# Gated cross-attention and expert layer: third part of the keys by subtraction on GpSimd, a third bank for scores, and a rewritten order of pieces

### Which function is being tuned?

```python
# B=32 batches, LQ=112 queries, D=256, LK=375 keys of width 128, 16 heads of 16
xn = layernorm(x)
q, k, v = xn @ Wq + bq, ctx @ Wk + bk, ctx @ Wv + bv
attn = softmax(q @ k.T / 4)                  # per head
x = x + tanh(g_xattn) * ((attn @ v) @ Wo + bo)
S = sigmoid(layernorm(x) @ Wg).T             # 8 experts, each takes its top 896 of 3584 tokens
x = x + tanh(g_ffn) * scatter_add(gate * (gelu(x2[I] @ W1 + b1) @ W2 + b2))
```

### What does the change do?

- From batch 4 on, one matmul makes a half of the keys (`keys_at_once`), and the two `negb` matmuls per batch are gone. ScalarE copies part 0 out in bf16, VectorE writes the difference of the bank and part 0 in fp32 into SBUF (`k_rest`), ScalarE copies part 1 from there, and GpSimd subtracts part 1 from it for part 2. The keys of batches 0 to 3 are made as before.
- These keys use the bank pO, in turn with the weighted values. The freed bank pK joins the two pS banks, so `scores_s` may run three maxima ahead.
- There are four P buffers instead of three, and the four quads of `weighted` stand together at the end of the step.
- All five engines get a new order of pieces in the step; the first step is m = -2, and the key stack's DMAs wait for GpSimd.

```diff
+        k_rest = [sb(f"k_rest{t}", [128, LK]) for t in range(2)]
...
-        P.append(room[:, 0:12 * LQ].rearrange("p (c n) -> p c n", c=3))
+        P += [room[:, i * 12 * LQ:(i + 1) * 12 * LQ].rearrange("p (c n) -> p c n", c=3) for i in range(2)]
...
-        FIRST, LAST, G = -1, B + 2, B // 4
+        FIRST, LAST, G = -2, B + 2, B // 4
...
+        C_PIECES = [("keys0", k_read[0], 5, EARLY_K, 1, 1 - EARLY_K), ("keys1", k_read[1], 5, EARLY_K, 1, 1 - EARLY_K), 
+                    ("weighted", o_copied, 1, 0, 1, 1)]
...
-            return pS[0] if b < EARLY_K and t == 1 else pK
+            return pO if b >= EARLY_K else pS[0] if t == 1 else pK
+
+        def s_bank(b, h):
+            return (pS[0], pS[1], pK)[(16 * b + h) % 3]
...
-            def stack_keys(b):
+            def stack_keys(b, slots):
                 for t in range(2):
-                    sp.wait_ge(k_cut[t], 3 * b + 3)
+                    if b < EARLY_K:
+                        sp.wait_ge(k_cut[t], 3 * b + 3)
+                    else:
+                        sp.wait_ge(k_low[t], b - EARLY_K + 1)
                 wait(sp, t_ready, 12 * (b - 4) + 12)
-                for s in range(len(K_SLOT)):
+                for s in slots:
                     sp.dma_start(kst[b % 4][s:ROWS:len(K_SLOT)], kp[b % 2][:, K_SLOT[s]]).then_inc(kst_loaded[b % 4], 16)
 
...
+                if live(m + 4, 3):
+                    stack_keys(m + 4, (0, 1))
+                    stack_keys(m + 4, (2, 3))
+                if live(m):
+                    x_again(m)
+                if live(m + 4, 3):
+                    stack_keys(m + 4, (4, 5))
+                if live(m + 2, 1):
+                    row_max(m + 2)
+                if live(m + 5, 4):
+                    stack_queries((m + 5) // 2, (3, 4, 5) if (m + 5) % 2 else (0, 1, 2))
+                if live(m + 8, 6):
+                    context(m + 8)
                 if live(m - 1):
-                    b = m - 1
-                    sp.wait_ge(x2_ready, b + 1)
...
+            def k_high_part(b, t):
+                act.wait_ge(k_ready[t], 3 * EARLY_K + b - EARLY_K + 1)
+                if t == 0:
+                    act.wait_ge(kst_loaded[(b - 2) % 4], 96 * ((b - 2) // 4 + 1))
+                act.activation(kp[b % 2][:, 0, t, 0:LK], k_bank(b, t)[:, 0:LK], ACT.Identity, bias=bk[:, t:t + 1])\
+                   .then_inc(k_high[t], 1)
+
+            def k_mid_part(b, t):
+                act.wait_ge(k_read[t], b - EARLY_K + 1)
+                act.activation(kp[b % 2][:, 1, t, 0:LK], k_rest[t][:], ACT.Copy).then_inc(k_mid[t], 1)
...
+                if live(m + 1):
+                    scores(m + 1, 0)
+                    scores(m + 1, 1)
+                    scores(m + 1, 2)
+                if live(m + 4, EARLY_K):
+                    k_mid_part(m + 4, 1)
+                if live(m - 2):
+                    logits_copy(m - 2)
+                if live(m + 5, EARLY_K):
+                    k_high_part(m + 5, 0)
+                if live(m + 1):
+                    scores(m + 1, 3)
+                    scores(m + 1, 4)
+                if live(m + 5, EARLY_K):
+                    k_mid_part(m + 5, 0)
+                if live(m + 2, 1):
+                    values(m + 2, 0)
+                if live(m + 1):
+                    scores(m + 1, 5)
+                if live(m + 2, 1):
+                    values(m + 2, 1)
+                if live(m + 1):
+                    scores(m + 1, 6)
...
+            def k_remainder(b, t):
+                dve.wait_ge(k_high[t], b - EARLY_K + 1)
+                wait(dve, k_low[t], b - EARLY_K)
+                dve.scalar_tensor_tensor(k_rest[t][:], k_bank(b, t)[:, 0:LK], bk[:, t:t + 1], kp[b % 2][:, 0, t, 0:LK],
+                                         ALU.add, ALU.subtract).then_inc(k_read[t], 1)
...
+                if live(m + 2, 1):
+                    max_high(m + 2)
+                if live(m + 5, EARLY_K):
+                    k_remainder(m + 5, 0)
                 if live(m):
                     denominators(m)
-                links(m - 1, 8, 9)
-                maxima_of(m + 2, 12)
-                if live(m + 5):
-                    k_third(m + 5, 0)
-                maxima_of(m + 2, 13)
+                if live(m + 2, 1):
+                    max_low(m + 2)
                 if live(m):
                     normalise(m)
-                maxima_of(m + 2, 14, 15)
-                links(m - 1, 9, 10)
-                if live(m + 2):
-                    max_parts(m + 2)
-                maxima_of(m + 3, 0, 1)
-                links(m - 1, 10, 11)
...
+                    score_max(m + 3, 3)
+                    score_max(m + 3, 4)
+                    score_max(m + 3, 5)
+                    score_max(m + 3, 6)
+                    score_max(m + 3, 7)
+                if live(m + 5, EARLY_K):
+                    k_remainder(m + 5, 1)
...
+            def k_low_part(b, t):
+                pool.wait_ge(k_mid[t], b - EARLY_K + 1)
+                pool.tensor_tensor(kp[b % 2][:, 2, t, 0:LK], k_rest[t][:], kp[b % 2][:, 1, t, 0:LK], ALU.subtract)\
+                    .then_inc(k_low[t], 1)
+
+            for m in range(FIRST, LAST):
+                if live(m + 5, EARLY_K):
+                    k_low_part(m + 5, 0)
+                    k_low_part(m + 5, 1)
...
-                wait(pe, s_used, 16 * b + h - 1)
-                pe.matmul(pS[h % 2][0:LQ, 0:LK], q_of(b, slice(0, ROWS), h), kst[b % 4][0:ROWS, h, 0:LK],
+                wait(pe, s_used, 16 * b + h - 2)
+                pe.matmul(s_bank(b, h)[0:LQ, 0:LK], q_of(b, slice(0, ROWS), h), kst[b % 4][0:ROWS, h, 0:LK],
                           start=True, stop=True).then_inc(s_ready, 1)
...
+            def keys_at_once(m, b, t):
+                bank_free(m, C_PIECES, f"keys{t}")
+                pe.wait_ge(ct_copied, b + 1)
+                pe.matmul(k_bank(b, t)[:, 0:LK], wk[:, t, :], cT[b % 4][:], start=True, stop=True).then_inc(k_ready[t], 1)
...
+                if live(m + 1):
+                    scores_t(m + 1, 0)
+                if live(m + 2, 1):
+                    scores_s(m + 2, 12)
+                if live(m + 1):
+                    scores_t(m + 1, 1)
+                if live(m + 2, 1):
+                    scores_s(m + 2, 13)
+                if live(m - 2):
+                    logits(m, m - 2)
+                if live(m + 1):
+                    scores_t(m + 1, 2)
+                if live(m + 2, 1):
+                    scores_s(m + 2, 14)
+                if live(m + 5, EARLY_K):
+                    keys_at_once(m, m + 5, 0)
+                if live(m + 1):
+                    scores_t(m + 1, 3)
+                if live(m + 2, 1):
+                    scores_s(m + 2, 15)
+                if live(m + 1):
+                    scores_t(m + 1, 4)
+                if live(m + 3, 2):
+                    pe.wait_ge(kst_loaded[(m + 3) % 4], 96 * ((m + 3) // 4 + 1))
+                    pe.wait_ge(qst_loaded[(m + 3) // 2 % 3], 96 * ((m + 3) // 6 + 1))
+                    scores_s(m + 3, 0)
+                if live(m):
+                    o_transposes(m, m)
+                if live(m + 2, 1):
+                    bank_free(m, A_PIECES, "values")
+                    values(m + 2, 0)
+                if live(m + 1):
+                    scores_t(m + 1, 5)
+                    scores_t(m + 1, 6)
+                if live(m + 3, 2):
+                    scores_s(m + 3, 1)
+                    scores_s(m + 3, 2)
+                if live(m + 2, 1):
+                    bank_free(m, B_PIECES, "values")
+                    values(m + 2, 1)
+                if live(m + 5, EARLY_K):
+                    keys_at_once(m, m + 5, 1)
+                if live(m + 1):
+                    scores_t(m + 1, 7)
+                if live(m + 3, 2):
+                    scores_s(m + 3, 3)
+                if live(m + 2, 1):
+                    bank_free(m, B_PIECES, "maxima")
+                    m_transpose(m + 2)
+                if live(m):
+                    cc_transposes(m, m)
+                if live(m + 3, 2):
+                    scores_s(m + 3, 4)
+                    scores_s(m + 3, 5)
+                if live(m + 1):
+                    scores_t(m + 1, 8)
+                    scores_t(m + 1, 9)
+                if live(m + 3, 2):
+                    scores_s(m + 3, 6)
+                if live(m - 1):
+                    x2_transposes(m, m - 1)
+                if live(m + 6, 5):
+                    bank_free(m, B_PIECES, "context")
+                    ct_transposes(m + 6)
+                if live(m + 3, 2):
+                    scores_s(m + 3, 7)
+                if live(m + 3, 1):
+                    scores_s(m + 3, 8)
+                if live(m):
+                    wo_product(m, m)
+                if live(m + 3, 1):
+                    scores_s(m + 3, 9)
+                    scores_s(m + 3, 10)
+                if live(m + 1):
+                    scores_t(m + 1, 10)
```

(122 more changed lines are left out.)

212 lines of the change are left out of this document (70 added, 142 removed).

### Where does the old version spend its time?

How to read it: one execution, slowest core, us unless ns; L and a number is a source line. 1 busy time by engine, 2 the same in 40 slices (tenths; PEclk the granted TensorE clock), 3 DMA queues, 4 the chain that set the end, 5 groups by cost and what they waited for, 6 DMA issues and landing times. The chain is left out here.

```text
span 914.3 us, 22338 instructions
## 1 busy us (share of the span) xinstructions
PE 829.3 (91%) x8392; PEld 672.4 (74%) x8392; DVE 699.8 (77%) x1900; ACT 571.8 (63%) x1251; POOL 234.5 (26%) x213
## 2 busy tenths in 40 slices
PE   5989999999999999999999304999999999999995
PEld 3545778778778778778777203888888989888885
DVE  6887898898898888888886785887686767674542
ACT  2655777777777777777766202839484766758471
POOL 5750000000000000000000233075464656654404
PEclk9999999999999999999999656999999999999998
DMA  8835675675675576676531301362616253544303
GB/s 186 200 81 115 141 167 145 147 172 142 145 172 139 147 173 147 139 175 149 119 83 33 114 0 41 105 151 69 134 47 138 52 131 56 137 106 96 35 7 41
DMA packets 96211, 104.64 MB, mean 114 GB/s; under 512 B 11744, under 2 KB 92272, under 8 KB 96112
## 3 DMA queue, kind: packets, MB, share of 16 engines
q1 hardware_dynamic: 84128, 88.50, 38.8%
q0 software_dynamic: 10752, 14.69, 9.5%
q10 hardware_dynamic: 1232, 0.12, 0.1%
HBM read 39.60 MB, written 14.68 MB: 59 GB/s over the span
## 5 line engine op out<-in xcount | busy, mean ns | idle before, releaser
L430 DVE TENSOR_REDUCE a_nm<-a_pS 112x1 f32<-112x375 f32 x512 | 265.1, 541 | 46.7 <-PE a_pS L692 45.9
L288 ACT ACTIVATE a_P<-a_pT 128x448 f32<-128x448 f32 x258 | 139.7, 555 | 57.3 <-PE a_pT L686 56.2
L692 PE MATMUL a_pS<-a_kst,a_qst 96*112 96x375 bf16 x512 | 165.0, 334 | 11.5 <-DVE a_nm L430 10.8
L1647 PE MATMUL e_p<-w2hl,e_hh 128*128 128x512 f32 x440 | 156.9, 397 | 0.0
L686 PEld LDWEIGHTS a_pT<-a_qst,a_kst 98*128 98x128 bf16 x1536 | 109.9, 98 | 36.2 <-issue 6.3
L686 PE MATMUL a_pT<-a_qst,a_kst 98*128 98x112 bf16 x1536 | 133.2, 212 | 1.8 <-ACT a_P L288 1.2
L1649 PE MATMUL e_p<-w2hl,e_hl 128*128 128x256 f32 x440 | 122.8, 279 | 0.0
L1441 POOL DMA_INDIRECT out_dram<-e_y,e_idx x56 | 89.3, 1595 | 110.6 <-ACT e_y L1480 104.6
L1153 POOL MEMSET r_factors<- 128x1 f32 x12 | 0.5, 102 | 451.9 <-POOLq L62 451.6
L1527 DVE TENSOR_TENSOR e_hl<-e_hid,e_hh 128x384 fp32r<-128x384 f32 (+1 forms) x128 | 77.8, 624 | 47.2 <-ACT e_hh L1473 46.3
L1647 PEld LDWEIGHTS e_p<-w2hl,e_hh 128*128 128x128 f32 x440 | 82.5, 187 | 18.5
(11 more groups left out here) (238 smaller groups left out, 1548.6 us busy)
## 6 DMA issues: line engine op xcount, KB each, us to landing
a_kst<-a_kp SPq DMA_DIRECT2D x192, 192.0 KB, 3.5
w<-in_L_ffn_W_dram SPq DMA_DIRECT2D x16, 1024.0 KB, 7.0
a_qst<-a_qp SPq DMA_DIRECT2D x96, 112.0 KB, 3.6
a_craw<-in_ctx_dram SPq DMA_DIRECT2D x32, 128.0 KB
a_room<-in_x_dram SPq DMA_DIRECT2D x8, 448.0 KB, 6.8
a_xb<-in_x_dram SPq DMA_DIRECT2D x32, 112.0 KB, 2.9
out_dram<-a_x SPq DMA_DIRECT2D x32, 112.0 KB, 1.9
xn_scratch<-a_x SPq DMA_DIRECT2D x32, 112.0 KB, 2.1
```

Of the source, the lines that this page charges most:

```text
L288: act.activation(P[(4 * b + quad) % 3][:, c, :], pT[u % 2][:, 0:4 * LQ], ACT.Exp).then_inc(exp_done, 1)
L430: dve.tensor_reduce(nm[:, h:h + 1], pS[h % 2][0:LQ, 0:LK], AXX, ALU.max, negate=True).then_inc(s_used, 1)
L692: pe.matmul(pS[h % 2][0:LQ, 0:LK], q_of(b, slice(0, ROWS), h), kst[b % 4][0:ROWS, h, 0:LK], start=True, stop=True).then_inc(s_ready, 1)
L1647: pe.matmul(p2[g % 2][:], hh[:, f, rows], T.w2hl[r % 2][:, f].rearrange("p q d -> p (q d)"), start=(f == 0), stop=(f == 7), skip_group_che ...
```

### What were the times without the change?

| what | value |
|---|---|
| time, median of 3 runs | 915.81 us (915.22 to 916.22) |
| the profiled execution's own time | 916.08 us |
| its span | 914.3 us |
| TensorE (PE) busy, whole span | 829.3 us, 91% |
| VectorE (DVE) busy, whole span | 699.8 us, 77% |
| ScalarE (ACT) busy, whole span | 571.8 us, 63% |
| GpSimd (POOL) busy, whole span | 234.5 us, 26% |
| TensorE busy in 300 to 400 us | 97.83 us of 100 |
| TensorE busy in 500 to 600 us | 51.35 us of 100 |

### What happened to the run time?

The kernel now needs 2.3% less time.

| | before | after |
|---|---|---|
| time, median of 4 runs | 915.99 us (915.22 to 916.22) | 894.2 us (893.92 to 896.1) |
| span of the profiled execution | 914.3 us | 892.4 us |
| TensorE busy, 300 to 400 us | 97.83 us | 99.75 us |
| VectorE busy, 300 to 400 us | 87.77 us | 97.43 us |
| one step of the loop, median distance of two O copies | 13.66 us | 12.71 us |

The ratio of the times is 0.9768 (95% interval 0.9751 to 0.9785); the medians lie 21.8 us apart. The first matmul of the routing starts at 517.14 us before and at 495.32 us after, 21.8 us earlier, so the whole difference is made in the attention stage.

A forecast was written before the change was run, and what follows sets the result against it. The prediction took TensorE to bound the loop, busy 97.83 of 100 us. Savings of 9 us (matmuls) and 10 us (third bank) gave 19 us, 896.8 us; it put the time slightly above, at 898 us, range 889 to 913.

The forecast's parts named there:

- Two bf16 matmuls per step less: On TensorE's list, two negb matmuls of 0.16 us go: 0.32 us per step in 28 steps, 9 us saved.
- The third bank: For scores, it removes TensorE's wait of 0.32 us for VectorE's maximum: 10 us saved over 32 steps.
- The quads in one group: Values on TensorE, put in one group: nothing added to the predicted saving.
- the sum: Matmuls and third bank together save 19 us, giving 896.8 us and a step of about 13.0 us.
- close, but not yet the bound: VectorE needs 12.0 us per step, so it would be 92% busy at a step of 13.0 us.
- a way to delay VectorE: GpSimd's subtractions could delay VectorE, close behind TensorE, and eat part of the gain; no separate size given.
- The feared way to the other side: Bank pO, used three times a step: TensorE might stand 1.2 us in 28 steps, 33 us lost, time 930 us.
- GpSimd's slack: GpSimd's two subtractions per step lengthen the way from keys to stack, which has most of a step of slack.

### Why the prediction came true, and where its reasons were short

The time fell from 915.99 to 894.2 us. The forecast was 898 us, within 889 to 913. The main cause: TensorE's list in one step of the loop is shorter and nearly free of waits, 12.71 us instead of 13.66 us. By the distances between its starts, the matmuls with negb are 0.32 us of that, waits around the scores 0.45 us, the values 0.14 us, and the transposes of the second norm 0.05 us.

- Two bf16 matmuls per step less, 0.16 us each, priced at 9 us over the 28 steps that make keys. The trace has them at 0.32 us per step. The price is that of an undisturbed TensorE: two such matmuls added to the fastest kernel (load of x issued earlier, one link ahead of a maximum) cost 9.9 us, added to the changed kernel 4.7 us. Taking them out in the old order gained nothing. The new way to the keys in the old order took 946 us, 30 us more than before; 10 of these went away when SyncE issued the key stack further back (934 us). In both, two links of VectorE per step ran beside GpSimd's subtractions and took up to 0.78 us instead of 0.16 us, about 0.9 us more per step.
- The third bank, priced at the wait that it removes, 0.32 us per step or 10 us. The scores lost more waiting than that, 0.45 us per step. But the step of the prediction that credits this to the bank is the weak one: the changed kernel with two banks took 977.8 us, so there the bank carries 84 us. And bank, keys and quads together in the old order took 974.9 us, 59 us more than before. With keys and quads changed, neither the bank without the order nor the order without the bank gains anything. The prediction counted the new order as worth nothing; every part of the change that was tried without it lost.
- The quads in one group, priced at nothing, gave 0.14 us of TensorE per step (2.59 to 2.45 us), about 4 us over 32 steps. Alone in the old order they cost 16.6 us (932.6 us), because the first of them had given VectorE time to finish x2: without it the transposes of x2 made TensorE stand 0.4 us in every step.
- That the sum came so near is in part luck. The step became 0.95 us shorter and not 0.67 us, which over 27 full steps would be 25.7 us; a few long steps took 3.3 us of it back, and the last four steps of the loop, to which the prediction gave a wait as well, gained nothing (45.6 us before, 46.5 us after).
- VectorE was called close, but not yet the bound, at 92% and a step of 13.0 us. It was busy 97.4 us of 100 and was a bound beside TensorE: moving GpSimd's two subtractions to it cost 14 us. The prediction named GpSimd's subtractions as a way to delay VectorE and gave it no number. It happened: link 9 of the layernorm, an instruction on one number per partition, took 0.55 us beside the subtraction and 0.15 us otherwise, 0.4 us in every step, and with that link ahead of a maximum, and so ahead of the subtraction, the time fell by 5.2 us. Link and maximum changed places in one edit, so a share of the maximum's later place in these 5.2 us can't be told apart.
- The feared way to the other side, the bank pO with three turns a step, did not come about in the changed kernel: the keys' matmuls hold TensorE for 1.26 us per step, as before (1.27 us). With the shared bank in the old order it did, at up to 0.4 us per step and not 1.2 us; there the quads also waited 1.0 us per step for the last exponentials.
- GpSimd's slack was taken for granted. The keys had it, but SyncE's list had not: the load of x, put behind transfers that wait for GpSimd, made VectorE wait up to 1.13 us in single steps of the changed kernel. Issued a step ahead, it took the time to 889.7 us, and with the link moved as well to 884.5 us.

What stays open: how much of the loss of the old order falls to each place, and how much to VectorE's links beside GpSimd. Each part was tried there with one placement only, other placements may lose less, and the new order with none of the other parts was not run.

### What carries over to other kernels?

Where two engines hand a result over per small piece, each through a few banks, the distance from start to start prices a removed instruction only if the pieces behind it find their banks free; recheck order, number of banks and the transfers' list together, because a part that wins in the set can lose 17 to 30 us alone. Before a piece goes to an idle GpSimd, look which VectorE instructions with two SBUF tensors will run beside it. After a change of order look at the few long steps, not only at the median step: here they pointed at one load behind a stalled transfer. And look for small instructions with a long duration, for a wait can sit inside the busy time.

### What did the runs show of the hardware?

In these traces a VectorE instruction with two tensors in SBUF that starts while GpSimd's subtraction runs lasts until that ends. In the changed kernel (120 to 450 us) that line of the links takes 0.546 us on average when it overlaps the subtraction (24 of 24, all of them link 9) and 0.155 us when it does not (53). In the fastest kernel link 9 starts just ahead of the subtraction, overlaps it and takes 0.149 us (26 of 26). With GpSimd's work twice, the difference of the two maxima parts (also two SBUF tensors) took 0.306 us on average, where the kernel before has 0.175 us. Instructions with one tensor in SBUF or with one in PSUM did not change beside the same subtraction: the maximum 0.54 us with it and without, the scaling of x2 0.40 us (0.405 before), the normalising product 0.410 us (0.415 before). The Trainium skill, page "SBUF — State Buffer", section "Who interferes with whom", says that an instruction of VectorE with two SBUF inputs contends with a GpSimd instruction that reads SBUF, that the pair of ports which they share is an exclusive lock, and that an instruction of VectorE with at most one SBUF input, outside the modes that use two ports, does not contend. The traces agree in all these cases.

The profile counts this as busy time of VectorE. It also counts TensorE as busy for 100.00 us of 100 both at a step of 12.71 us (load of x earlier) and at 12.55 us (the link moved as well). Matmuls overlap in the records, so a short wait between two of them leaves no idle time; it shows only in the distance from start to start (scores for the maxima 10.96 against 10.53 us in four steps).
